# Group averages of the statistics on VectorE by 32x32 transposes in place of small TensorE matmuls

**Trace summary.** How to read it: one execution, slowest core, us unless ns; L and a number is a source line. 1 busy time by engine, 2 the same in 40 slices (tenths; PEclk the granted TensorE clock), 3 DMA queues, 4 the chain that set the end, 5 groups by cost and what they waited for, 6 DMA issues and landing times.

```text
span 805.8 us, 11776 instructions
## 1 busy us (share of the span) xinstructions
PE 769.1 (95%) x4704; PEld 457.5 (57%) x4704; DVE 710.7 (88%) x800; ACT 590.1 (73%) x712; POOL 55.2 (7%) x71
## 2 busy tenths in 40 slices
PE   0499999999999999999999999999999999999997
PEld 0256555555565555656555565655556555555554
DVE  7999999999899898989989898998989899898623
ACT  6998989777767777777777868777786877774232
POOL 0000000000000000000000000000000000000000
PEclk9999999999999999999999999999999999999999
DMA  8220988777687677777766778766677776654656
GB/s 356 80 81 1 253 303 240 193 194 207 212 227 208 206 168 192 214 227 200 221 197 176 203 208 235 200 206 178 177 221 220 200 226 197 178 120 127 154 120 200
DMA packets 24087, 155.66 MB, mean 193 GB/s; under 512 B 2784, under 2 KB 3296, under 8 KB 20064
## 3 DMA queue, kind: packets, MB, share of 16 engines
q0 software_dynamic: 8928, 49.78, 34.6%
q1 hardware_dynamic: 15104, 105.13, 34.1%
HBM read 103.52 MB, written 51.38 MB: 192 GB/s over the span
## 4 chain that ended last, share of the span: by engine, by line
PE 82%; ACT 6%; DVE 5%; DMA 4%; issue 3%; SPq 0%; ACTq 0%; DVEq 0%
PE PS L1067 81%; DMA out<-Y 2%; ACT Z L426 2%; ACT unread L379 1%; DMA X<-x 1%; DMA Y<-x 1%; DVE GB L748 1%; ACT Z L333 1%; ACT Z L337 1%; DVE Z L797 1%; DVE U L789 1%; PE PS L1040 0%; DVE FC L735 0%; DVE U L793 0%; DVE U L785 0%
## 5 line engine op out<-in xcount | busy, mean ns | idle before, releaser
L1067 PE MATMUL PS<-Z,filt 128*128 128x392 f16 (+1 forms) x4608 | 760.7, 326 | 2.8 <-DVE Z L797 1.5
L1067 PEld LDWEIGHTS PS<-Z,filt 128*128 128x128 f16 x4608 | 446.7, 97 | 308.8 <-issue 3.5
L797 DVE SCALAR_TENSOR_TENSOR Z<-U,scale,Z 128x3136 f16<-128x3136 f32 (+1 forms) x35 | 110.3, 3155 | 49.2 <-ACT Z L426 49.2
L497 ACT ACTIVATE Y<-PS,bias,alpha 128x784 f32<-128x784 f32 x61 | 61.2, 1003 | 59.1 <-PE PS L1067 58.2
L322 POOL DMA_DIRECT2D Y<-x x62 | 53.8, 868 | 735.1 <-ACT Y L497 644.7
L473 ACT ACTIVATE M<-PS 128x784 f32<-128x784 f32 x64 | 52.3, 818 | 66.0 <-PE PS L1067 66.0
L426 ACT ACTIVATE Z<-U,scale 128x3136 f16<-128x3136 f32 (+1 forms) x35 | 92.2, 2638 | 7.9 <-DVE scale L724 5.1
L379 ACT ACTIVATE unread<-X,neg_mean 128x3136 bf16<-128x3136 f32 x32 | 92.8, 2898 | 0.2
L361 ACT ACTIVATE X<-X 128x3136 f32<-128x3136 f32 x30 | 84.3, 2810 | 0.7 <-DMA X<-x 0.7
L827 DVE SCALAR_TENSOR_TENSOR PQD<-M,PS 128x784 f32<-128x784 f32 x64 | 61.7, 964 | 21.6 <-PE PS L1067 21.6
L426 ACT ACTIVATE Z<-U,scale_out 128x1568 f16<-128x1568 f32 x30 | 48.0, 1599 | 38.6 <-DVE U L779 38.6
(11 more groups left out here) (104 smaller groups left out, 343.9 us busy)
## 6 DMA issues: line engine op xcount, KB each, us to landing
X<-x SPq DMA_DIRECT2D x31, 1568.0 KB, 7.6
Y<-x POOLq DMA_DIRECT2D x62, 784.0 KB, 7.2
out<-Y SPq DMA_DIRECT2D x62, 784.0 KB, 4.0
Z<-w SPq DMA_DIRECT2D x3, 768.0 KB, 11.4
X<-x SPq DMA_DIRECT2D x2, 784.0 KB, 4.9
out<-Y SPq DMA_DIRECT2D x3, 392.0 KB, 4.5
out<-Y SPq DMA_DIRECT2D x2, 196.0 KB, 3.5
bias<-b SPq DMA_DIRECT2D x1, 1.0 KB, 12.5
```

The lines of the kernel that those rows point to most:

```text
L497: ins = act.activation(Y[:, k % YSLOTS, 0:TILE:TILE - 1], outer_banks(k), ACT.Relu, bias=bias[:, c:c + 1], scale=alpha[:, :])
L797: dve.scalar_tensor_tensor(z_rows(slot, 1, h, places), source, factor[:, u // 2 % 2, h:h + 1], z_rows(slot, 0, h, places), ALU.mult, ALU.s ...
L1067: ins = pe.matmul(PS[:, bank, at:at + e - a], filt[:, i, kw, half, c * P:(c + 1) * P], Z[:, slot, part, half, PLACE[i], a:e], start=fresh ...
```

**Starting point.**

- median of 3 runs: 808.06 us (807.11 to 808.6)
- profiled execution, its own time: 807.55 us
- its span: 805.8 us
- TensorE busy: 769.1 us, 95% of the span
- VectorE busy: 710.7 us, 88%
- ScalarE busy: 590.1 us, 73%
- mean granted TensorE clock: 0.999 of full speed
- chain that ended last: PE 82%, ACT 6%, DVE 5%, DMA 4%, issue 3%

**Computes.**

```python
def _gn(v, G=32, eps=1e-5):
    B_, H_, W_, C_ = v.shape
    g = v.reshape(B_, H_, W_, G, C_ // G)
    m = jnp.mean(g, axis=(1, 2, 4), keepdims=True)
    s = jnp.var(g, axis=(1, 2, 4), keepdims=True)
    return ((g - m) / jnp.sqrt(s + eps)).reshape(v.shape)

t = 0.7 * jnp.mean(jnp.abs(W))                      # _threshold
kept = jnp.where(W > t, W, 0.0) + jnp.where(W < -t, W, 0.0)
alpha = jnp.sum(jnp.abs(kept)) / jnp.sum(jnp.abs(kept) > 0)
w_q = alpha * jnp.sign(jnp.sign(W + t) + jnp.sign(W - t))
y = conv(_gn(x), w_q, strides (1, 1), 'SAME', NHWC/HWIO)
out = x + relu(y + b)
# x (16, 56, 56, 256) float32, W (3, 3, 256, 256), b (256,)
```

**Modification.** For images 3 to 15, `neg_mean` and `spread` are widened to 32 columns (zero beyond the first two). VectorE transposes each 32x32 square, so that the channels of a square lie along the row, sums every 8 neighbours, and transposes the four sums, each repeated 8 times, back onto the partitions. The factor 1/8 goes into the operations that use the sums. The three operations of each statistic are interleaved with the steps of a serve. The two matmuls of these images leave TensorE's order. The four scale operations of an even unit move out of its first serve to between the operations that follow, and its second serve moves ahead of its low inner part. Unit 7 becomes pairwise, GpSimd sets two more tiles, and the order of ScalarE's work changes, by a list of its own for unit 6 and the end of unit 5, and in single places for the later units.

```diff
@@ -24,6 +25,8 @@
 OUTER_FACTOR = -1.5
 SPLIT_SCALE = 32.0
+SQUARE = 32
+ON_PE = 3
 
 PIXELS = ROWS * COLS
@@ -76,13 +79,17 @@
         bias = sb("bias", [P, HALVES])
         sums = sb("sums", [P, HALVES])
-        neg_mean = sb("neg_mean", [P, HALVES])
+        neg_mean = sb("neg_mean", [P, SQUARE])
         squares = sb("squares", [P, HALVES])
         mean = sb("mean", [P, HALVES])
...
         mean6 = sb("mean6", [P, 2, HALVES])
         dev2 = sb("dev2", [P, HALVES])
-        spread = sb("spread", [P, HALVES])
+        spread = sb("spread", [P, SQUARE])
+        turned = sb("turned", [P, SQUARE])
+        group_sums = sb("group_sums", [P, SQUARE // GROUP_CH])
+        neg_sums = sb("neg_sums", [P, SQUARE])
+        var_sums = sb("var_sums", [P, SQUARE])
         std = sb("std", [P, HALVES])
         inv0 = sb("inv0", [P, HALVES])
@@ -190,7 +198,7 @@
 
 
-        PAIRWISE = (3, 5)
+        PAIRWISE = (3, 5, 7)
 
         def inner_turn(u):
@@ -302,13 +310,15 @@
             pool.memset(eps[:, :], EPS).then_inc(consts_made, 1)
             pool.memset(group_avg[:, :], 1.0 / GROUP_CH).then_inc(consts_made, 1)
+            pool.memset(neg_mean[:, :], 0.0).then_inc(consts_made, 1)
+            pool.memset(spread[:, :], 0.0).then_inc(consts_made, 1)
             g_view = group_avg[:, :].rearrange("p (g e) -> p g e", e=GROUP_CH)
-            pool.wait_ge(consts_made, 3)
+            pool.wait_ge(consts_made, 5)
 
             pool.affine_select(out=g_view, in_=g_view, compare_op=ALU.is_ge, fill=0.0, base=0,
                                pattern=[[-GROUP_CH, P // GROUP_CH], [0, GROUP_CH]],
                                channel_multiplier=1).then_inc(consts_made, 1)
-            pool.wait_ge(consts_made, 4)
+            pool.wait_ge(consts_made, 6)
             pool.affine_select(out=g_view, in_=g_view, compare_op=ALU.is_ge, fill=0.0, base=GROUP_CH - 1,
                                pattern=[[GROUP_CH, P // GROUP_CH], [0, GROUP_CH]],
@@ -386,9 +396,11 @@
                     act.wait_ge(dev_made, 2 * i)
                     act.wait_ge(edges_made, 2 * i)
-                act.mul(mean6[:, par, :], PS[:, B_STATS, NEG_AT:NEG_AT + HALVES], -6.0)
-                act.mul(neg_group[:, :], PS[:, B_STATS, NEG_AT:NEG_AT + HALVES], 1.0)
-                act.mul(mean[:, :], PS[:, B_STATS, NEG_AT:NEG_AT + HALVES], -1.0).then_inc(mean_made, 1)
+                share = 1.0 if i < ON_PE else 1.0 / GROUP_CH
+                source = PS[:, B_STATS, NEG_AT:NEG_AT + HALVES] if i < ON_PE else neg_sums[:, 0:HALVES]
+                act.mul(mean6[:, par, :], source, -6.0 * share)
+                act.mul(neg_group[:, :], source, share)
+                act.mul(mean[:, :], source, -share).then_inc(mean_made, 1)
                 act.wait_ge(mean_made, i + 1)
                 for h in range(HALVES):
@@ -414,8 +426,12 @@
             def deviation(i):
                 act.wait_ge(var_avg, i + 1)
-                act.activation(std[:, :], PS[:, B_STATS, VAR_AT:VAR_AT + HALVES], ACT.Sqrt, bias=eps[:, :]
-                               ).then_inc(std_made, 1)
+                if i < ON_PE:
+                    act.activation(std[:, :], PS[:, B_STATS, VAR_AT:VAR_AT + HALVES], ACT.Sqrt, bias=eps[:, :]
+                                   ).then_inc(std_made, 1)
+                else:
+                    act.activation(std[:, :], var_sums[:, 0:HALVES], ACT.Sqrt, bias=eps[:, :],
+                                   scale=1.0 / GROUP_CH).then_inc(std_made, 1)
 
             def outer_scale(i):
@@ -609,41 +625,68 @@
             copy_m13(8)
             relu_inner(6)
+            high_outer(5)
+            relu_outer(6)
             group_mean(3)
-            high_outer(5)
-
-            for u in range(6, UNITS):
+            copy_p(8)
+            relu_inner(7)
+            channel_squares(7)
+            spreads(3)
+            copy_m13(9)
+            edges(6)
+            relu_outer(7)
+            copy_p(9)
+            deviation(3)
+            copy_m13(10)
+            high_inner(6)
+            outer_scale(3)
+            high_outer(6)
+            relu_inner(8)
+            relu_outer(8)
+            copy_p(10)
+            relu_inner(9)
+            sum_and_mean(8)
+
+            for u in range(7, UNITS):
                 even = u % 2 == 0
-                relu_outer(2 * u - 6)
-                copy_p(2 * u - 4)
-                relu_inner(2 * u - 5)
+                if u > 7:
+                    relu_outer(2 * u - 6)
+                    copy_p(2 * u - 4)
+                    relu_inner(2 * u - 5)
                 if u + 1 < UNITS:
                     channel_squares(u + 1)
...
                     spreads(u // 2)
                     copy_m13(2 * u - 3)
+                    edges(u)
                     deviation(u // 2)
-                    edges(u)
                     relu_outer(2 * u - 5)
+                    copy_p(2 * u - 3)
                     high_inner(u)
                     outer_scale(u // 2)
-                    copy_p(2 * u - 3)
+                    if u == 8:
+                        copy_m13(2 * u - 2)
                     high_outer(u)
                     relu_inner(2 * u - 4)
-                    copy_m13(2 * u - 2)
+                    if u > 8:
+                        copy_m13(2 * u - 2)
                     if u + 2 < UNITS:
                         sum_and_mean(u + 2)
                 else:
                     copy_m13(2 * u - 3)
-                    high_inner(u)
+                    if u in PAIRWISE:
+                        high_pair(u, 0)
+                        high_pair(u, 1)
+                    else:
+                        high_inner(u)
                     relu_outer(2 * u - 5)
                     relu_inner(2 * u - 4)
...
                     if u + 2 < UNITS:
                         sum_and_mean(u + 2)
+                    copy_m13(2 * u - 2)
                     high_outer(u)
-                    copy_m13(2 * u - 2)
                     if u + 2 < UNITS:
                         group_mean((u + 2) // 2)
@@ -706,18 +749,58 @@
+
+
+            def mean_step(i, n):
+                at = 4 * (i - ON_PE)
+                if n == 0:
+                    dve.wait_ge(neg_made, 2 * i + 2)
+                    dve.wait_ge(avg_step, at) if at else dve.wait_ge(consts_made, 7)
+                    dve.transpose(turned[:, :], neg_mean[:, :]).then_inc(avg_step, 1)
+                elif n == 1:
+                    dve.wait_ge(avg_step, at + 1)
+                    if i > ON_PE:
+                        dve.wait_ge(var_avg, i)
+                    dve.tensor_reduce(group_sums[:, :], by_group(turned), AXIS_X, ALU.add).then_inc(avg_step, 1)
+                else:
+                    dve.wait_ge(avg_step, at + 2)
+                    dve.transpose(by_group(neg_sums), for_all(group_sums)).then_inc(neg_avg, 1)
+
+            def var_step(i, n):
+                at = 4 * (i - ON_PE) + 2
+                if n == 0:
+                    dve.wait_ge(spread_made, 2 * i + 2)
+                    dve.wait_ge(avg_step, at)
+                    dve.transpose(turned[:, :], spread[:, :]).then_inc(avg_step, 1)
+                elif n == 1:
+                    dve.wait_ge(avg_step, at + 1)
+                    dve.wait_ge(neg_avg, i + 1)
+                    dve.tensor_reduce(group_sums[:, :], by_group(turned), AXIS_X, ALU.add).then_inc(avg_step, 1)
+                else:
+                    dve.wait_ge(avg_step, at + 2)
+                    dve.transpose(by_group(var_sums), for_all(group_sums)).then_inc(var_avg, 1)
+
+            def by_group(tile):
+                return tile[:, :].rearrange("p (g e) -> p g e", e=GROUP_CH)
+
+            def for_all(sums_of):
+                return sums_of[:, :].unsqueeze(2).broadcast_to([P, SQUARE // GROUP_CH, GROUP_CH])
+
+
             def scale_step(i, n):
                 at, par = 3 * i, i % 2
+                share = 1 if i < ON_PE else GROUP_CH
+                var = PS[:, B_STATS, VAR_AT:VAR_AT + HALVES] if i < ON_PE else var_sums[:, 0:HALVES]
                 if n == 0:
                     dve.wait_ge(std_made, i + 1)
...
                 elif n == 1:
                     dve.wait_ge(stat_step, at + 1)
-                    dve.scalar_tensor_tensor(corr[:, :], PS[:, B_STATS, VAR_AT:VAR_AT + HALVES], EPS, inv0[:, :],
+                    dve.scalar_tensor_tensor(corr[:, :], var, share * EPS, inv0[:, :],
                                              ALU.add, ALU.mult).then_inc(stat_step, 1)
                 elif n == 2:
                     dve.wait_ge(stat_step, at + 2)
-                    dve.scalar_tensor_tensor(corr2[:, :], corr[:, :], -0.5 * SPLIT_SCALE, inv0[:, :],
+                    dve.scalar_tensor_tensor(corr2[:, :], corr[:, :], -0.5 * SPLIT_SCALE / share, inv0[:, :],
                                              ALU.mult, ALU.mult).then_inc(stat_step, 1)
                 else:
@@ -758,7 +841,10 @@
```

(75 more changed lines are left out.)

**Effect.** The kernel now needs 0.62% less time.

The changed kernel takes 803.31 us (median of 4 runs, 802.19 to 803.66), the one before 808.32 us over the same 4 rounds. The ratio is 0.9938 with a 95% interval of 0.9923 to 0.9954, so the change is worth 5.0 us, between 3.7 and 6.2. The forecast was 804.0 us, with a range of 802.6 to 806.2.

What follows compares the result with a forecast made beforehand. The prediction took TensorE, busy throughout, to bound the kernel: 808.06 us less 3.1 for the statistics steps of 13 images and 0.9 for image 3's wait gives 804.0 us, with a range of 802.6 to 806.2.

Steps and rivals of the forecast that it cites:

- TensorE sets the time: Steady state, 300 to 400 us: TensorE busy throughout, VectorE for 91.5 us, ScalarE for 75; statistics steps stand on its path.
- The size of a step: TensorE's order, images 3 to 15: both statistics steps together cost 0.24 us an image, 3.1 us for 13 images.
- Image 3: Variance step of image 3 at 143.35 us: TensorE's wait behind ScalarE's spread, about 1 us, goes; counted as 0.9 us.
- VectorE's added work: Six small operations, about 1 us an image, swallowed by VectorE's idle time, 3.20 us of it ahead of odd unit's low part.
- The even unit: Its scale comes later, but serving the other block ahead of its low part fills a wait that is there anyway.
- The way to the other side: ScalarE's copy and high part 1.5 us later: TensorE waits 0.8 us in 12 images, about 814 us; slower had chance 0.06.

**Why the prediction was right.**

**The main cause.** The forecast said that TensorE sets the time and that taking two small matmul steps per image out of its order gives back their own time. That is the cause of most of the gain. In the kernel before, 288 products and two steps took 47.52 us an image; in the changed kernel 288 products take 47.26 us and nothing stands between them. With empty matmuls of the same shape put back at the 26 places, waiting for nothing and read by nobody, the kernel took 806.42 us against 803.31 changed and about 808.2 before: 3.1 of the 5.0 us are TensorE's own time in these steps. No experiment isolates the other 1.9 us: by the traces 1.1 us of them are a wait in image 3, and the rest lies for the most part behind TensorE's last product.

**The size of a step.** The forecast took 0.24 us an image for both steps, 3.1 us in all. The traces bear 0.26 us, 3.4 us for 26 steps, and the empty steps gave 3.1 us in the timed medians. The matmul that was removed has two columns, but it is float32 with its own 128x128 weights: in the trace before, a weight load of this kind lasts 188 ns and one of the float16 products 97 ns. The Trainium skill, in "TensorE: Matmul & The Clock Gate", section "Weight-path perf modes — Fast Weight Load (FWL) and DoubleRow", says that the fast weight load is on for 128 weights of any type but float32; the two durations agree with that. In its section "Back-to-back issue gap" the same page of the Trainium skill gives N / 2.4 + 2.5 ns for one isolated matmul of N columns at full clock; an estimate from it for this kernel's mix of 392 and 378 columns is 164 ns, and the trace shows 164.1 at a granted clock of 1.0. That section also says that the formula over-counts in a stream of large matmuls, and gives about 131 ns each for 512 columns there; the 4008 matmuls in a row of this trace do not bear that out.

**Image 3.** The forecast gave 0.9 us for a wait of TensorE for ScalarE's spread, which stood only in image 3. This term was somewhat small: of the 4.45 us by which TensorE's work from 106.7 us on is shorter, 24 steps of the later images explain 3.1, and image 3 the other 1.3, two steps included, so about 1.1 for the wait. Counted at 164.1 ns a product, about 1.3 us of waiting went and 0.2 us came: in the changed kernel TensorE waits a little for ScalarE's output rows at 138.5 us (its weight load stands idle for 0.47 us there), which the forecast did not have. The spread came no earlier in the changed kernel. It came 0.7 us later (it ends at 144.02 us and not at 143.31), and only because TensorE no longer needed it did that cost nothing. With image 3 alone back on TensorE the wait was there again and longer, 1.36 us by the trace, and the kernel took 804.34 us.

**What did not bring the gain.** With every average back on TensorE, and ScalarE's new order, the pairwise unit 7 and the moved scale operations kept, the kernel took 808.91 us, 1.0008 of the kernel before (0.9999 to 1.0017). The reordering brings nothing without the removal. It is meant to make room for the longer statistics chain; that it is needed for this is not shown, as the removal was not tried under the old order.

**VectorE's added work.** The forecast said that about 1 us an image would be swallowed, because VectorE idled 3.2 us an image ahead of one low part, waiting for ScalarE and so for TensorE. The size held, and the work was swallowed, but most of it not in that wait. In the stretch from 200 to 700 us, some 10.6 images, VectorE is busy 463.88 us against 454.74 in the kernel with all averages on TensorE and the new order, 0.9 us an image. Between the same two kernels the odd unit's wait of 3.1 us hardly moved (3.10 to 3.09 us), while the wait for TensorE ahead of an even unit's second serve fell from 1.00 to 0.17 us. That is the wait which the forecast named only for the late scale; all six operations of an image come ahead of it. The long wait was the reserve: with the six operations issued twice the short one was used up and the long one fell to 2.79 us, and the kernel took 802.88 us, so there was room for twice the work.

**The even unit.** The forecast said that its scale would come later and that serving the other block (turning its banks into output rows) ahead of the low part would fill a wait. Counted from the start of the first serve, the scale starts at 5.9 us (426.94 to 432.80) where it was 2.5 (429.17 to 431.68), but the serve of the second block and the low part together end after 13.3 us (440.19 us less 426.94) instead of 13.7. The wait of 0.83 us ahead of that low part is gone.

**The way to the other side.** The forecast's strongest danger was that ScalarE's copy and high part for the odd unit would come late and that TensorE would wait in 12 images, for about 814 us. ScalarE's copy waits 1.59 us for TensorE in both kernels, so the order ahead of it never reached it, and there is no such wait in the trace.

**What is left.** The forecast gain was 4.0 us, the measured one 5.0 with an interval of 3.7 to 6.2, and TensorE's part in the profiled executions 4.45. The further 0.9 us between the two profiled spans lie behind TensorE's last product, in the landing of the last store, for which the forecast had no term. From the last addition of VectorE to the end of the span there were 3.9 us before and 4.0 in the kernel with all averages back; there were 3.0 to 3.2 in the changed kernel and in those with empty steps, with image 3 alone back on TensorE, and with doubled operations. With one trace of each kernel it stays open whether this part hangs on the change or only differs from execution to execution. What is shown as gain is the 3.1 us of the steps and, by the traces, the 1.1 us of image 3.

**What to carry to other kernels.**

When an engine is busy throughout and its stream of instructions is the chain, an instruction of two columns is paid in full, and here 26 steps of two such instructions were worth 3.1 us; look for small work in that stream that another engine can do inside a wait that is there anyway. Find first the wait that will swallow it, and ask what ends it: here both waits that could take it ended with TensorE, so that work ahead of them was free, and twice the work too. Read the waits again after the change: the one that gives way may be another than the largest. A step that waits for another engine costs its wait as well, even if it happens once in the warm-up, so take it out where the producer is late rather than hurry the producer.

**What the runs showed of the hardware.**

- A reduction over neighbouring partitions ran on VectorE in three small operations: a 32x32 transpose of a 128x32 float32 tile took 0.20 us, the sum of 8 neighbours in the row 0.18 us, and the transpose back, with its input repeated by the access pattern, 0.20 us. Two columns of statistics needed no more, as each group of 8 channels lies inside one square. The Trainium skill, in "VectorE: DVE Perf Modes", section "The three transpose paths", says that this transpose works on 32x32 blocks only; the placement of the sums in these runs agrees.
- Between large operations these cost less than they last: the two transposes and the sum of a doubled statistic start 0.09 to 0.13 us apart.
- A matmul step of two float32 passes over two columns between float16 products cost TensorE 0.13 us, at a granted clock of 1.0, whether anything waited for it or not.
- The same store, early in the program, landed up to 1.3 us later in some executions than in others, and TensorE paid for it. VectorE waited 0.3 to 0.7 us for it at 101 us in four of the traces, and 1.59 and 1.61 us in two (all averages back, and empty steps); in these two alone TensorE then waited about 0.8 us for ScalarE at 115 us. This lies ahead of the matmuls and of the VectorE operations in which these kernels differ. Why the store landed later is not known.
